# Attention and experts on one core: y of two units set in place together by eight DMA transfers, query tiles in the order 0, 3, 1, 2

## The chip, the cores and the metric

The kernel runs on one core of one Trainium2 chip. The metric is the device time of one execution in microseconds (us). Three timed executions of the kernel before gave a median of 366.78 us, from 364.02 to 367.08.

## What is computed

One layer on x of 4 batches, 512 tokens and 128 channels, all in float32: a layer norm, whose result goes into causal attention and into a layer of experts; both results are added to x.

```
xn  = layernorm(x)
kv  = (xn @ w_kv_down) @ w_kv_up            # k and v, 16 heads of 64
q   = xn @ w_q
att = softmax(where(causal, q k^T * 64**-0.5, -inf))
y   = att v                                  # per head, joined to 1024 columns
x + y @ w_out + experts(xn)
# experts: per token the best of 8 by xn @ Wg.T; of that one
#   gelu((layernorm(xn) * ln_scale + ln_bias) @ W1 + b1) @ W2 + b2
```

Float32 accuracy is reached with products of float32r parts: an operand is split in a high and a low part, and three matmuls (high x high, high x low, low x high) are added up.

## The kernel before, in words

**Units.** The attention is cut into 32 units. A unit is one pair of heads (128 columns of the 1024) of one batch. Units come in four rounds of eight: round r has the pairs 2r and 2r + 1 and goes through the four batches, so unit u belongs to pair 2(u // 8) + u % 2 and to batch u % 8 // 2. Units 2m and 2m + 1 are thus the same batch and neighbouring pairs.

**One step.** All engines run their own program, written out by hand, and meet by semaphores. In `step(u)` TensorE (lines 910 to 978) first makes the raw scores for the row maxima of unit u + 1 (`max_round`, line 881, which needs `QH`, `KH` and, by the wait on `v_q` in line 919, `QL` of unit u + 1), then the transposed scores of unit u with the maximum subtracted through the row `mrow` (`score_tile`, line 870), then the denominators and the weighted values of unit u - 1 (lines 904 to 907 and 898), then the projections of q and k of unit u + 2 (lines 840 and 846) and of v of unit u + 1 (line 855). ScalarE does the exponentials (line 483), the high parts `QH` and `KH` (lines 466 and 470) and the logarithm and exponential with which the denominators are inverted. GpSimd does the causal mask and the partial sums. VectorE finds the maxima (line 671), transposes them (`turn_blocks`, line 681), refines the inverse (lines 689 and 693), multiplies the values of unit u - 1 by it into the buffer `y_now` (`normalise`, line 701), and then makes the low parts `QL` and `KL` of unit u + 2 (lines 655 and 659), in this order.

**From y_now to yT.** The sums for y stand in PSUM in four streams of 32 partitions: head h and group c, where group 0 holds the query tiles 0 and 3 of the batch and group 1 the tiles 1 and 2 (a tile is 128 queries). A stream holds its 64 head columns as two halves a. `set_in_place(u)` on SyncE moves them to their place in `yT` (partition = column of the pair, free axis = pair, token) by eight DMA transfers, one for each h, a and c, 32 partitions by two tiles of 128. Group 0 goes to tiles 0 and 3, which lie apart; group 1 to tiles 1 and 2, which lie together. `normalise(u)` waits until those of unit u - 1 have landed (`d_y`), since there is one `y_now`.

**SyncE's queue.** Its DMAs are issued one after the other, in this order for each u: `turn(u)`, four transfers that bring the transposed maxima into `mrow` (line 269; they wait for `turn_blocks(u)` and for the scores of unit u - 1); at the two last units of a round the weights of the next round (`w_qk`, line 289, behind the last projection of k that reads the old ones; `w_v`, line 292, behind the last of v); in unit 24 `w_out`; then `set_in_place(u - 2)`, which waits for `normalise(u - 2)`. In VectorE's program `turn_blocks(u)` stands directly ahead of `normalise(u - 2)`.

**The last part.** Behind unit 31's scores TensorE transposes the normed rows `xhat` (line 1015) and the choice of the experts (line 1021), four tiles to a batch, makes the hidden layer (line 1029), and sums ten blocks for each batch (`output_block`): eight from `yT` against `w_out`, two from the experts. The result is transposed back (`output_rows`, line 1074), VectorE adds x (line 793), which SyncE has loaded again (line 305) once unit 30's probabilities are read, and SyncE writes it out (line 309), the last batch in two parts. ScalarE waits for `d_y` of a block's unit before it splits the block (line 541).

The step on TensorE, the waits that the sections below speak of among them:

```
if more:
    pe.wait_ge(a_k, u + 2)
    pe.wait_ge(v_q, u + 2)
    pe.wait_ge(v_x, 6 * u + 6)
    max_round(u + 1, 0)
pe.wait_ge(v_k, u + 1)
```

Of the kernel before, what the change touches and what calls it, by code (L numbers as in the profile page):

```python
# [22 lines left out]
P = 128  # L23
# [4 lines left out]
def attention_and_experts(nc, x, w_kv_down, w_kv_up, w_q, w_out, wg, ln_scale, ln_bias, w1, b1, w2, b2, out):  # L28
# [3 lines left out]
    DH = 64  # L32
# [13 lines left out]
    with ExitStack() as ctx:  # L46
# [61 lines left out]
        minus = sb("minus", [P, P], F32R)  # L108
        scratch = sb("scratch", [P, 512])
        rden = sb("rden", [P, 256])  # L110
        y_now = sb("y_now", [P, 512])

# [4 lines left out]
        outT = [PR[1][0][:, 0:512], PR[1][0][:, 512:1024]]  # L117
        res = [vs1[:, 0:512], scratch[:]]

# [113 lines left out]
        PARTS += [(B - 1, 0, TT // 2, rbank[1]), (B - 1, TT // 2, TT, be)]  # L233

        def source(n):
            b, r = n // BLOCKS, n % BLOCKS
            c = slice(b * T, (b + 1) * T)
            return yT[:, r, c] if r < PAIRS else gT[:, r - PAIRS, c]
# [6 lines left out]
        def _(sp):  # L245
# [25 lines left out]

            def set_in_place(u):

                p, b = 2 * (u // ROUND) + u % 2, u % ROUND // 2
                sp.wait_ge(v_n, u + 1)
                for h in range(2):
                    for a in range(2):
                        y = yT[h * DH + 32 * a:h * DH + 32 * a + 32, p, b * T:(b + 1) * T].rearrange("p (t c) -> p t c", c=P)
                        for c, tiles in enumerate((y[:, 0:4:3, :], y[:, 1:3, :])):
                            sp.dma_start(tiles, y_now[stream(h, c), a * 256:(a + 1) * 256].rearrange("p (t c) -> p t c", c=P)  # L280
                                         ).then_inc(d_y[u % 2], 16)

            for u in range(UNITS):
                turn(u)
                r = (u + 2) // ROUND
                if r < ROUNDS and u % ROUND == ROUND - 2:
                    sp.wait_ge(v_fold, 6)
                    sp.wait_ge(s_k, ROUND * r)
                    sp.dma_start(w_qk[:].bitcast(F32), w_later[:, 2 * (r - 1):2 * r, 0:4, :].bitcast(F32)).then_inc(d_wqk, 16)
                if r < ROUNDS and u % ROUND == ROUND - 1:  # L290
                    sp.wait_ge(s_v, ROUND * r)
                    sp.dma_start(w_v[:].bitcast(F32), w_later[:, 2 * (r - 1):2 * r, 4:6, :].bitcast(F32)).then_inc(d_wv, 16)
                if u == ROUND * (ROUNDS - 1):
                    sp.wait_ge(d_wqk, 16 * (ROUNDS - 1))
                    sp.wait_ge(d_wv, 16 * (ROUNDS - 1))
                    sp.dma_start(wout_sb.rearrange("p (r c) -> p r c", c=C),
                                 w_out.rearrange("(r p) c -> p r c", p=P)).then_inc(d_late, 16)
                if u > 1:
                    set_in_place(u - 2)

            set_in_place(UNITS - 2)
            sp.wait_ge(s_l, UNITS - 1)
            sp.wait_ge(s_y, UNITS - 1)
            for b in range(B):
                sp.dma_start(x_again[b].rearrange("p (t c) -> p t c", c=C), x_v[:, b * TT:(b + 1) * TT, :]).then_inc(d_xa[b], 16)
            set_in_place(UNITS - 1)
            for n, (b, t0, t1, _) in enumerate(PARTS):
                sp.wait_ge(v_o, n + 1)
                sp.dma_start(out_v[:, b * TT + t0:b * TT + t1, :],
                             res[b % 2][:, t0 * C:t1 * C].rearrange("p (t c) -> p t c", c=C)).then_inc(d_out[b % 2], 16)  # L310
            for i in range(2):
                sp.wait_ge(d_out[i], 16 * sum(b % 2 == i for b, _, _, _ in PARTS))

# [112 lines left out]
        def _(act):  # L426
# [106 lines left out]
            def split_high(n):  # L533
# [5 lines left out]
                else:  # L539
                    u = ROUND * (r // 2) + 2 * b + r % 2  # L540
                    act.wait_ge(d_y[u % 2], 128 * (u // 2 + 1))
                nc.scalar.activation(RING[n % len(RING)][0], source(n), ACT.Copy).then_inc(a_hi, 1)
# [23 lines left out]
        def _(dve):  # L566
# [129 lines left out]
            def normalise(u):  # L696
                dve.wait_ge(v_r2, u + 1)
                dve.wait_ge(s_y, u + 1)
                if u > 0:
                    dve.wait_ge(d_y[(u - 1) % 2], 128 * ((u + 1) // 2))  # L700
                nc.vector.scalar_tensor_tensor(out=y_now[:].rearrange("p (a q) -> p a q", a=2),  # L701
                                               in0=bl[:].rearrange("p (a q) -> p a q", a=2), scalar=-1.0,
# [78 lines left out]
            for n in range(G * B + 4, B * BLOCKS + BLOCKS):  # L781
                if n < B * BLOCKS:
                    split_low(n)
                if n % BLOCKS == BLOCKS - 1 and n > BLOCKS:

                    for part, (b, t0, t1, src) in enumerate(PARTS):
                        if b == n // BLOCKS - 1:
                            dve.wait_ge(s_o, part + 1)
                            if b >= 2:
                                dve.wait_ge(d_out[b % 2], 16)  # L790
                            dve.wait_ge(d_xa[b], 16)
                            c = slice(t0 * C, t1 * C)
# [4 lines left out]
        def _(pe):  # L797
# [212 lines left out]
            for b in range(B):  # L1010
# [3 lines left out]
                for j in range(TT):  # L1014
                    last = nc.tensor.transpose(tb[b][:, j * P:(j + 1) * P], xhat[:, b * TT + j, :], ident[:])
                last.then_inc(p_xhatT, 1)
            pe.wait_ge(v_pick, 2)
            for b in range(B):
                pe.wait_ge(a_xhatT, b + 1)
                for j in range(TT):  # L1020
                    last = mm(tb[b][0:AGAIN + E, j * P:(j + 1) * P], pick2[:, b * TT + j, :], ident_r[:],
                              start=True, stop=True)
# [98 lines left out]
```

## Time and profile before

| what | value |
|---|---|
| median of three timed executions | 366.78 us (364.02 to 367.08) |
| the profiled execution | 364.89 us |
| its span, from the first to the last instruction | 362.8 us |
| mean granted clock of TensorE | 0.979 |
| busy share of TensorE, VectorE, ScalarE, GpSimd | 93%, 81%, 58%, 60% |

All rows come from the one profiled execution, and their times count from the start of its span. Its own time is the span and some 2 us around it. An engine's row in the timeline gives the start and the duration in us; a bracket behind it is the time for which the engine stood idle before, with what ended it. The rows of SPq are DMA issues: their duration is that of the issue on SyncE's queue, not of the transfer. A busy TensorE is not one at its peak, because matmuls overlap; how far apart its units start says more.

### The profile page before, as it was taken

Reading aid. Unit: us, or ns where it says so; the run is one execution under the profiler, and the core shown is the slowest. Engines: PE = TensorE matmul, PEld = TensorE weight load, DVE = VectorE, ACT = ScalarE, POOL = GpSimd, SP = SyncE. Lnnn points to the kernel's source line nnn. Section 1 sums busy time; section 2 is a strip of 40 time slices with the busy share of each in tenths; the row PEclk is TensorE's granted clock in tenths of the full one; section 3 lists DMA queues with packets and bytes.
Section 4 is the critical chain, followed back from the end, with each engine's and each line's share of the span. In section 5 each row is a group of like instructions: output and inputs, shape, how many; then the busy total and the mean of one; then the engine's idle time right before and its main releaser. Section 6 shows DMA issues by size and latency. Waiting matters only on the chain.

```text
span 362.8 us, 10830 instructions
## 1 busy us (share of the span) xinstructions
PE 339.2 (93%) x4104; PEld 275.0 (76%) x4104; DVE 292.6 (81%) x828; ACT 210.0 (58%) x435; POOL 218.0 (60%) x371
## 2 busy tenths in 40 slices
PE   1898898999999999999999999999999999999995
PEld 1494787788778888888788888887788888766784
DVE  5947887788778888888788888877888889498995
ACT  1721665566556666655555556665556565786871
POOL 5010688777666667667666767766667667731441
PEclk9975999999999999999999999999999999999999
DMA  7200001112211111122111111223111111141001
GB/s 252 77 0 2 0 11 38 32 35 86 60 32 39 35 28 39 29 85 60 33 36 34 31 31 32 89 62 90 31 32 31 31 37 34 37 135 28 29 29 58
DMA packets 28998, 17.16 MB, mean 47 GB/s; under 512 B 6890, under 2 KB 27540, under 8 KB 28948
## 3 DMA queue, kind: packets, MB, share of 16 engines
q1 hardware_dynamic: 28804, 16.42, 16.1%
q8 instruction: 32, 0.52, 0.6%
q14 instruction: 18, 0.15, 0.1%
q10 hardware_dynamic: 144, 0.07, 0.1%
HBM read 4.54 MB, written 1.05 MB: 15 GB/s over the span
## 4 chain that ended last, share of the span: by engine, by line
PE 84%; DVE 4%; ACT 3%; issue 3%; DMA 2%; POOL 2%; SPq 1%; DVEq 0%; POOLq 0%
PE st L870 22%; PE st L898 19%; PE by L840 8%; PE st L855 6%; PE bq L846 6%; PE by L881 4%; PE st L1063 2%; PE st L1058 2%; PE st L1057 2%; PE be L904 2%; PE be L905 2%; PE be L881 2%; DMA yT<-in_L_attn_x_dram 1%; DVE yT L607 1%; PE st L827 1%
## 5 line engine op out<-in xcount | busy, mean ns | idle before, releaser
L483 ACT ACTIVATE PR<-st 128x512 f32<-128x512 f32 (+1 forms) x192 | 87.2, 529 | 46.7 <-PE st L870 46.7
L365 POOL TENSOR_SCALAR_AFFINE_SELECT PR<-PR 128x256 f32<-128x256 f32 x128 | 49.1, 407 | 82.0 <-ACT PR L483 82.0
L898 PE MATMUL st<-PR,VS 128*32 128x128 f32 (+1 forms) x1792 | 75.9, 320 | 0.0
L898 PEld LDWEIGHTS st<-PR,VS 128*32 128x32 f32 x1792 | 56.6, 110 | 17.2 <-ACT PR L483 5.8
L369 POOL TENSOR_TENSOR PS<-PR 128x384 f32<-128x384 f32 x64 | 64.7, 1011 | 5.3
L466 ACT ACTIVATE QH<-by 128x512 fp32r<-128x512 f32 x32 | 19.2, 600 | 68.1 <-PE by L840 68.0
L375 POOL TENSOR_TENSOR PS<-PS,PR 128x256 f32<-128x256 f32 x64 | 49.0, 765 | 5.0
L870 PE MATMUL st<-QH,KH 64*128 64x512 f32 (+3 forms) x256 | 46.4, 337 | 0.1
L870 PE MATMUL st<-mrow,minus 64*128 64x512 f32 (+3 forms) x256 | 44.2, 323 | 0.7 <-DMA mrow<-mxT 0.6
L870 PE MATMUL st<-QL,KH 64*128 64x512 f32 (+3 forms) x256 | 44.2, 321 | 0.0
L870 PE MATMUL st<-QH,KL 64*128 64x512 f32 (+3 forms) x256 | 43.9, 320 | 0.0
L671 DVE CUSTOM_DVE_ANT_0 by<-by,neg_qk 128x512 f32<-128x512 f32 (+1 forms) x63 | 35.8, 568 | 6.4 <-PE bd L881 4.1
L671 DVE CUSTOM_DVE_ANT_0 bd<-bd,neg_qk 128x512 f32<-128x512 f32 x64 | 38.3, 598 | 0.2 <-PE be L881 0.2
L701 DVE SCALAR_TENSOR_TENSOR y_now<-st,scratch 128x512 f32<-128x512 f32 x32 | 22.1, 692 | 19.2 <-DMA yT<-y_now 17.8
L671 DVE DVE_READ_ACCUMULATOR2_ANT mx<- 128x1 fp32r x256 | 36.2, 142 | 0.0
L377 POOL TENSOR_TENSOR PS<-PS,PR 128x128 f32<-128x128 f32 x64 | 30.5, 477 | 5.0
L881 PE MATMUL by<-KH,QH 64*128 64x512 f32 (+1 forms) x63 | 24.1, 383 | 7.8 <-issue 5.7
L840 PE MATMUL by<-xh,w_qk 128*128 128x512 f32 x64 | 28.9, 452 | 2.4 <-DVE mx L671 1.3
L655 DVE TENSOR_TENSOR QL<-by,QH 128x512 fp32r<-128x512 f32 x32 | 22.0, 686 | 10.0 <-ACT QH L466 9.8
L870 PEld LDWEIGHTS st<-mrow,minus 64*128 64x128 f32 x256 | 26.8, 187 | 2.7 <-DMA mrow<-mxT 2.3
L671 DVE CUSTOM_DVE_ANT_0 be<-be,neg_qk 128x128 f32<-128x128 f32 (+2 forms) x65 | 27.5, 465 | 1.3 <-PE bq L881 1.3
L870 PEld LDWEIGHTS st<-QH,KL 64*128 64x128 f32 x256 | 27.1, 187 | 0.6
(247 smaller groups left out, 814.0 us busy)
## 6 DMA issues: line engine op xcount, KB each, us to landing
yT<-y_now SPq DMA_DIRECT2D x256, 32.0 KB, 1.9
mrow<-mxT SPq DMA_DIRECT2D x128, 1.0 KB
w_qk<-w_later SPq DMA_DIRECT2D x3, 512.0 KB, 3.3
yT<-in_L_attn_x_dram SPq DMA_DIRECT2D x4, 256.0 KB, 3.8
yT<-in_L_attn_w_kv_up_dram SPq DMA_DIRECT2D x4, 256.0 KB, 5.8
w_v<-w_later SPq DMA_DIRECT2D x3, 256.0 KB, 2.6
yT<-in_L_attn_w_q_dram SPq DMA_DIRECT2D x1, 512.0 KB, 6.1
w_later<-in_L_attn_w_out_dram SPq DMA_DIRECT2D x1, 512.0 KB
```

What stands on the lines that cost most here:

```text
L365: nc.gpsimd.affine_select(out=blocks, in_=blocks, compare_op=ALU.is_ge, fill=0.0, base=0, pattern=[[0, 2], [1, P]], channel_multiplier=-1) ...
L369: nc.gpsimd.tensor_tensor(PS[i][h][:, 0:384], pr[:, 128:512], pr[:, 512:896], ALU.add).then_inc(g_s1, 1)
L375: nc.gpsimd.tensor_tensor(ps[:, 128:384], ps[:, 128:384], pr[:, 1024:1280], ALU.add).then_inc(g_s1, 1)
L377: nc.gpsimd.tensor_tensor(ps[:, 256:384], ps[:, 256:384], pr[:, 896:1024], ALU.add).then_inc(g_s, 1)
L483: nc.scalar.activation(PR[i][h][:, c0:c0 + w], st[h][bank_n][:, 0:w], ACT.Exp).then_inc(a_e, 1)
L655: nc.vector.tensor_tensor(QL[i][:], by[:], QH[i][:].bitcast(F32), ALU.subtract).then_inc(v_q, 1)
L671: last = nc.vector.tensor_tensor_reduce(out=src[:, c0:c0 + w], in0=src[:, c0:c0 + w], in1=neg_qk[:, 512 - w:512], scale=1.0, scalar=-3.0e3 ...
L701: nc.vector.scalar_tensor_tensor(out=y_now[:].rearrange("p (a q) -> p a q", a=2), in0=bl[:].rearrange("p (a q) -> p a q", a=2), scalar=-1. ...
L840: last = mm(by[:], w_qk[:, k % 2, w, :], xx[:, c], start=n == 0, stop=n == 2)
L870: last = mm(st[h][bank_n][:, c0:c0 + w], left[HALF[h], kk], right[HALF[h], T - w:T], start=n == 0, stop=n == 3)
L881: last = mm(banks[h][:, c0:c0 + w], QH[i][HALF[h], j * P:(j + 1) * P], KH[i][HALF[h], 0:w], start=True, stop=True)
L898: last = mm(dst, VS[s][:, j, v0:v0 + 32], moved, start=j == 0, stop=j == 3 - c)
```

## The change

`y_now` becomes 128 x 2 x 512, a half for each unit of a couple. `set_in_place(m)` moves the units 2m and 2m + 1 at once: eight transfers of 32 partitions by two pairs by 256 tokens (64 KB) in place of sixteen of 32 KB. For this both groups of tiles must lie together in `yT`: a batch's tiles stand there as 0, 3, 1, 2, and so they do in all that is added to y later. The transposes of `xhat` and of the choice read their tiles in this order, x is reloaded in it (two transfers to a batch), and the output is put back in the right order as it is written (eight transfers for five). SyncE calls `set_in_place(m)` behind `turn(2m + 3)` and whatever weights are loaded there; `normalise(u)` waits for the couple before its own, m - 1. The second result buffer moves from `scratch` to the upper half of `VS[1]`.

```diff
--- before.py
+++ after.py
@@ -106,16 +106,16 @@
         ident_r = sb("ident_r", [P, P], F32R)
         mrow = sb("mrow", [P, 512], F32R)
         minus = sb("minus", [P, P], F32R)
-        scratch = sb("scratch", [P, 512])
+        scratch = sb("scratch", [P, 256])
         rden = sb("rden", [P, 256])
-        y_now = sb("y_now", [P, 512])
+        y_now = sb("y_now", [P, 2, 512])
 
         w_free = w_later[:].bitcast(F32).rearrange("p r w c -> p (r w c)")
         wout_sb = w_free[:, 0:PAIRS * C]
         vs0, vs1 = (v[:].rearrange("p t c -> p (t c)") for v in VS)
         x_again = [PR[0][0][:, 0:512], PR[0][0][:, 512:1024], vs0[:, 0:512], vs0[:, 512:1024]]
         outT = [PR[1][0][:, 0:512], PR[1][0][:, 512:1024]]
-        res = [vs1[:, 0:512], scratch[:]]
+        res = [vs1[:, 0:512], vs1[:, 512:1024]]
 
 
         maskT = xl[0:AGAIN + E, :]
@@ -231,6 +231,10 @@
 
         PARTS = [(b, 0, TT, rbank[b % 2]) for b in range(B - 1)]
         PARTS += [(B - 1, 0, TT // 2, rbank[1]), (B - 1, TT // 2, TT, be)]
+
+
+        ORDER = (0, 3, 1, 2)
+        HALVES = (slice(0, 4, 3), slice(1, 3))
 
         def source(n):
             b, r = n // BLOCKS, n % BLOCKS
@@ -269,16 +273,16 @@
                     sp.dma_start(mrow[0:DH + 1:DH, :].bitcast(F32).rearrange("h (j g p) -> h j g p", g=4, p=32)[:, :, g, :],
                                  mxT[32 * g:32 * g + 2, :, :]).then_inc(d_m[u % 2], 16)
 
-            def set_in_place(u):
-
-                p, b = 2 * (u // ROUND) + u % 2, u % ROUND // 2
-                sp.wait_ge(v_n, u + 1)
+            def set_in_place(m):
+
+                r, b = m // B, m % B
+                sp.wait_ge(v_n, 2 * m + 2)
                 for h in range(2):
                     for a in range(2):
-                        y = yT[h * DH + 32 * a:h * DH + 32 * a + 32, p, b * T:(b + 1) * T].rearrange("p (t c) -> p t c", c=P)
-                        for c, tiles in enumerate((y[:, 0:4:3, :], y[:, 1:3, :])):
-                            sp.dma_start(tiles, y_now[stream(h, c), a * 256:(a + 1) * 256].rearrange("p (t c) -> p t c", c=P)
-                                         ).then_inc(d_y[u % 2], 16)
+                        for c in range(2):
+                            t0 = b * T + c * 256
+                            sp.dma_start(yT[h * DH + 32 * a:h * DH + 32 * a + 32, 2 * r:2 * r + 2, t0:t0 + 256],
+                                         y_now[stream(h, c), :, a * 256:(a + 1) * 256]).then_inc(d_y[m % 2], 16)
 
             for u in range(UNITS):
                 turn(u)
@@ -295,21 +299,23 @@
                     sp.wait_ge(d_wv, 16 * (ROUNDS - 1))
                     sp.dma_start(wout_sb.rearrange("p (r c) -> p r c", c=C),
                                  w_out.rearrange("(r p) c -> p r c", p=P)).then_inc(d_late, 16)
-                if u > 1:
-                    set_in_place(u - 2)
-
-            set_in_place(UNITS - 2)
+                if u > 2 and u % 2:
+                    set_in_place(u // 2 - 1)
+
             sp.wait_ge(s_l, UNITS - 1)
             sp.wait_ge(s_y, UNITS - 1)
             for b in range(B):
-                sp.dma_start(x_again[b].rearrange("p (t c) -> p t c", c=C), x_v[:, b * TT:(b + 1) * TT, :]).then_inc(d_xa[b], 16)
-            set_in_place(UNITS - 1)
+                for c, tiles in enumerate(HALVES):
+                    sp.dma_start(x_again[b].rearrange("p (t c) -> p t c", c=C)[:, 2 * c:2 * c + 2, :],
+                                 x_v[:, b * TT:(b + 1) * TT, :][:, tiles, :]).then_inc(d_xa[b], 16)
+            set_in_place(UNITS // 2 - 1)
             for n, (b, t0, t1, _) in enumerate(PARTS):
                 sp.wait_ge(v_o, n + 1)
-                sp.dma_start(out_v[:, b * TT + t0:b * TT + t1, :],
-                             res[b % 2][:, t0 * C:t1 * C].rearrange("p (t c) -> p t c", c=C)).then_inc(d_out[b % 2], 16)
+                for c in range(t0 // 2, t1 // 2):
+                    sp.dma_start(out_v[:, b * TT:(b + 1) * TT, :][:, HALVES[c], :],
+                                 res[b % 2][:, 2 * c * C:2 * (c + 1) * C].rearrange("p (t c) -> p t c", c=C)).then_inc(d_out[b % 2], 16)
             for i in range(2):
-                sp.wait_ge(d_out[i], 16 * sum(b % 2 == i for b, _, _, _ in PARTS))
+                sp.wait_ge(d_out[i], 16 * B)
 
         @block.gpsimd
         def _(pool):
@@ -537,8 +543,8 @@
                 if r >= PAIRS:
                     act.wait_ge(v_gm, G * b + r - PAIRS + 1)
                 else:
-                    u = ROUND * (r // 2) + 2 * b + r % 2
-                    act.wait_ge(d_y[u % 2], 128 * (u // 2 + 1))
+                    m = B * (r // 2) + b
+                    act.wait_ge(d_y[m % 2], 128 * (m // 2 + 1))
                 nc.scalar.activation(RING[n % len(RING)][0], source(n), ACT.Copy).then_inc(a_hi, 1)
 
             for n in range(len(RING)):
@@ -696,9 +702,10 @@
             def normalise(u):
                 dve.wait_ge(v_r2, u + 1)
                 dve.wait_ge(s_y, u + 1)
-                if u > 0:
-                    dve.wait_ge(d_y[(u - 1) % 2], 128 * ((u + 1) // 2))
-                nc.vector.scalar_tensor_tensor(out=y_now[:].rearrange("p (a q) -> p a q", a=2),
+                m = u // 2
+                if m > 0:
+                    dve.wait_ge(d_y[(m - 1) % 2], 128 * ((m + 1) // 2))
+                nc.vector.scalar_tensor_tensor(out=y_now[:, u % 2, :].rearrange("p (a q) -> p a q", a=2),
                                                in0=bl[:].rearrange("p (a q) -> p a q", a=2), scalar=-1.0,
                                                in1=scratch[:, 0:256].unsqueeze(1).to_broadcast([P, 2, 256]),
                                                op0=ALU.mult, op1=ALU.mult).then_inc(v_n, 1)
@@ -787,8 +794,8 @@
                         if b == n // BLOCKS - 1:
                             dve.wait_ge(s_o, part + 1)
                             if b >= 2:
-                                dve.wait_ge(d_out[b % 2], 16)
-                            dve.wait_ge(d_xa[b], 16)
+                                dve.wait_ge(d_out[b % 2], 32)
+                            dve.wait_ge(d_xa[b], 32)
                             c = slice(t0 * C, t1 * C)
                             nc.vector.tensor_tensor(res[b % 2][:, c], src[:, c], x_again[b][:, c],
                                                     ALU.add).then_inc(v_o, 1)
@@ -1012,13 +1019,13 @@
                 if b == 3:
                     pe.wait_ge(a_e, 6 * UNITS - 1)
                 for j in range(TT):
-                    last = nc.tensor.transpose(tb[b][:, j * P:(j + 1) * P], xhat[:, b * TT + j, :], ident[:])
+                    last = nc.tensor.transpose(tb[b][:, j * P:(j + 1) * P], xhat[:, b * TT + ORDER[j], :], ident[:])
                 last.then_inc(p_xhatT, 1)
             pe.wait_ge(v_pick, 2)
             for b in range(B):
                 pe.wait_ge(a_xhatT, b + 1)
                 for j in range(TT):
-                    last = mm(tb[b][0:AGAIN + E, j * P:(j + 1) * P], pick2[:, b * TT + j, :], ident_r[:],
+                    last = mm(tb[b][0:AGAIN + E, j * P:(j + 1) * P], pick2[:, b * TT + ORDER[j], :], ident_r[:],
                               start=True, stop=True)
                 last.then_inc(p_maskT, 1)
 
```

SyncE's queue, first at a change of round. Before, from the `mrow` of unit 7 (rows L269) to that of unit 8; `w_v` is the weights of v of the next round, and the y rows are unit 5's, tiles 0 and 3 (2x128) and tiles 1 and 2 (256) in turn:

```order
L269 DMA mrow<-mxT 2x4x32 x4
L292 DMA w_v<-w_later 128x2x256
L280 DMA yT<-y_now 32x2x128
L280 DMA yT<-y_now 32x256
L280 DMA yT<-y_now 32x2x128
L280 DMA yT<-y_now 32x256
L280 DMA yT<-y_now 32x2x128
L280 DMA yT<-y_now 32x256
L280 DMA yT<-y_now 32x2x128
L280 DMA yT<-y_now 32x256
L269 DMA mrow<-mxT 2x4x32 x4
```

The same stretch of the changed kernel, from the `mrow` of unit 6 to those of units 8 and 9:

```order
L273 DMA mrow<-mxT 2x4x32 x4
L293 DMA w_qk<-w_later 128x2x512
L273 DMA mrow<-mxT 2x4x32 x4
L296 DMA w_v<-w_later 128x2x256
L284 DMA yT<-y_now 32x2x256 x8
L273 DMA mrow<-mxT 2x4x32 x8
```

The y transfers of unit 4, which stood behind `w_qk`, are gone from there; those of units 4 and 5 stand together behind `w_v`. Two `mrow` groups follow with nothing between them.

Then the end of the queue. Before, the last y rows of unit 30, the reload of x (into `PR` and `VS`), the y of unit 31, and the output:

```order
L280 DMA yT<-y_now 32x2x128
L280 DMA yT<-y_now 32x256
L305 DMA PR<-in_L_attn_x_dram 128x4x128 x2
L305 DMA VS<-in_L_attn_x_dram 128x4x128 x2
L280 DMA yT<-y_now 32x2x128
...
L280 DMA yT<-y_now 32x256
L309 DMA out_dram<-VS 128x4x128
L309 DMA out_dram<-scratch 128x4x128
L309 DMA out_dram<-VS 128x4x128
L309 DMA out_dram<-scratch 128x2x128 x2
```

The changed kernel, from the y of units 28 and 29 to the end:

```order
L284 DMA yT<-y_now 32x2x256 x8
L309 DMA PR<-in_L_attn_x_dram 128x2x128 x4
L309 DMA VS<-in_L_attn_x_dram 128x2x128 x4
L284 DMA yT<-y_now 32x2x256 x8
L315 DMA out_dram<-VS 128x2x128 x8
```

The reload has moved ahead of unit 30's y, which now goes with unit 31's; reload and output are in pieces of two tiles.

## Rows read from the trace of the kernel before

**Rows 1.** The page, busy time of TensorE and the chain that ended last

```profile
PE 339.2 (93%) x4104; PEld 275.0 (76%) x4104; DVE 292.6 (81%) x828; ACT 210.0 (58%) x435; POOL 218.0 (60%) x371
...
PE 84%; DVE 4%; ACT 3%; issue 3%; DMA 2%; POOL 2%; SPq 1%; DVEq 0%; POOLq 0%
```

**Rows 2.** List of waits: engine, line, releaser, us in total, times, longest

```profile
DVE y_now L701 <- DMA yT<-y_now: 17.8, 17, 1.7
...
PE by L881 <- issue: 5.7, 10, 0.9
```

**Rows 3.** Timeline of TensorE, first matmul of a unit: start, duration, [idle before]

```profile
60.32 0.46 PE L881 MATMUL by<-KH,QH 64*128 64x512 f32 x1 [0.94 <-issue]
...
105.71 0.47 PE L881 MATMUL by<-KH,QH 64*128 64x512 f32 x1 [0.86 <-issue]
...
157.74 0.47 PE L881 MATMUL by<-KH,QH 64*128 64x512 f32 x1
...
166.41 0.46 PE L881 MATMUL by<-KH,QH 64*128 64x512 f32 x1
...
175.60 0.47 PE L881 MATMUL by<-KH,QH 64*128 64x512 f32 x1 [0.58 <-issue]
...
281.34 0.47 PE L881 MATMUL by<-KH,QH 64*128 64x512 f32 x1 [0.37 <-issue]
```

**Rows 4.** Timeline of VectorE, line 701 (`normalise`)

```profile
94.84 0.69 DVE L701 SCALAR_TENSOR_TENSOR y_now<-st,scratch 128x512 f32<-128x512 f32 x1 [1.37 <-DMA yT<-y_now]
...
104.32 0.69 DVE L701 SCALAR_TENSOR_TENSOR y_now<-st,scratch 128x512 f32<-128x512 f32 x1 [1.60 <-DMA yT<-y_now]
...
112.23 0.69 DVE L701 SCALAR_TENSOR_TENSOR y_now<-st,scratch 128x512 f32<-128x512 f32 x1
...
164.74 0.69 DVE L701 SCALAR_TENSOR_TENSOR y_now<-st,scratch 128x512 f32<-128x512 f32 x1 [0.52 <-DMA yT<-y_now]
...
174.21 0.69 DVE L701 SCALAR_TENSOR_TENSOR y_now<-st,scratch 128x512 f32<-128x512 f32 x1 [1.32 <-DMA yT<-y_now]
...
234.97 0.69 DVE L701 SCALAR_TENSOR_TENSOR y_now<-st,scratch 128x512 f32<-128x512 f32 x1 [0.86 <-DMA yT<-y_now]
...
244.20 0.69 DVE L701 SCALAR_TENSOR_TENSOR y_now<-st,scratch 128x512 f32<-128x512 f32 x1 [1.40 <-DMA yT<-y_now]
...
262.32 0.69 DVE L701 SCALAR_TENSOR_TENSOR y_now<-st,scratch 128x512 f32<-128x512 f32 x1 [1.17 <-DMA yT<-y_now]
```

**Rows 5.** Timeline of SyncE's queue: start, time of the issues together, line, count

```profile
110.66 2.25 SPq L269 DMA_DIRECT2D mrow<-mxT  x4
112.95 5.16 SPq L280 DMA_DIRECT2D yT<-y_now  x8
...
166.39 0.67 SPq L292 DMA_DIRECT2D w_v<-w_later  x1
167.11 5.74 SPq L280 DMA_DIRECT2D yT<-y_now  x8
```

**Rows 6.** DMA issues with sizes and landing, and the tile `y_now` (ns of an issue)

```profile
yT<-y_now SPq DMA_DIRECT2D x256, 32.0 KB, 1.9
...
w_qk<-w_later SPq DMA_DIRECT2D x3, 512.0 KB, 3.3
...
w_v<-w_later SPq DMA_DIRECT2D x3, 256.0 KB, 2.6
...
L280 SPq DMA_DIRECT2D yT<-y_now x256: 557/608/1548, 51.7 to 329.6; - x128
...
DMA to landing us min/median/max: 1.8/1.9/3.7
```

**Rows 7.** Timeline of SyncE's queue, last y transfers and last output

```profile
324.62 5.58 SPq L280 DMA_DIRECT2D yT<-y_now  x8
...
360.03 0.89 SPq L309 DMA_DIRECT2D out_dram<-scratch  x2
```

## Prediction, made before the changed kernel was run

> **What bounds the kernel now.** I read the page first. TensorE is busy 93% of the span and makes up 84% of the chain that ended last [rows 1], so time is to be had only where TensorE stands still. Next the list of waits [rows 2]. The largest wait with a DMA behind it is VectorE's: 17.8 us in 17 waits, line 701 (`normalise`) for the transfer that empties `y_now`. TensorE itself has 5.7 us in ten gaps ahead of line 881, the first matmul of a unit. To see whether the one makes the other I read the timeline of both. TensorE's units start 8.67 us apart (157.74 to 166.41) when nothing disturbs them, and 9.19 apart before 175.60, where the gap is 0.58 [rows 3]. In that unit VectorE had waited 1.32 us at 174.21; one unit earlier it waited 0.52, and TensorE lost nothing [rows 4]. The link is `QL`, which VectorE computes behind `normalise` and which TensorE's line 881 needs. A wait of up to 1.32 - 0.52 = 0.80 us is therefore covered (the lost 0.52 is 9.19 - 8.67), and what lies above it reaches TensorE one for one. A second unit bears this out: a wait of 1.60 at 104.32 stands with a gap of 0.86 at 105.71, of which 0.06 is there in every unit [rows 3, 4].
>
> Why does the transfer land late? SyncE's queue shows it [rows 5]. It issues four `mrow` transfers in 2.25 us and eight `yT<-y_now` transfers in 5.16 us, together 7.4 of the 8.67 us of a unit, whatever they carry. At a change of round it also issues `w_v`, not before 166.39, and the y transfers behind it start 2.3 us later than their data allow. With only 1.3 us to spare per unit such a delay takes several units to wear off. Late in the loop the waits hold themselves up: y starts 0.72 us after its `normalise` (112.23 to 112.95), however late that is, takes 5.2, and lands up to 3.7 us after its last issue, so that the next `normalise` is late again [rows 4, 5, 6].
>
> What is to be had: ten gaps of 5.7 us (0.94 the first, 0.37 the last), less 0.06 in each, 5.1 us [rows 2, 3].
>
> **The change part by part.** *Half the y transfers.* 128 issues go, of a median 608 ns [rows 6] (645 from start to start: 5.16 / 8 [rows 5]). On SyncE that is 128 x 0.645 = 83 us, all beside TensorE, worth only what the late landings cost. Odd units no longer wait, since the transfer they ask for has already been waited for by the even unit ahead. An even unit waits for the pair before it. Call N the time at which `normalise` of an odd unit starts. The next even one is ready at N + 8.67, and TensorE loses nothing until N + 9.47. The pair's issues start at N + 0.72 (112.23 to 112.95), end 5.16 later, and the last lands 1.9 - 0.65 = 1.25 after that: N + 7.1 [rows 4, 5, 6]. So an ordinary pair has 2.3 us in hand, and as it only comes every second unit, a lateness is not passed on. The stalls of the first units and of the last round should go.
>
> *Size of one transfer.* Each carries 64 KB where it carried 32. The trace has none of that shape. Its issue: from below 2.25 / 4 = 0.56 from start to start (`mrow`, 1 KB), from above 0.67 + 0.04 (`w_v`, 256 KB in one) [rows 5]; both forms of y (64 runs of 512 B, 32 of 1 KB) fall in 557 to 612 but for a few, so I take 0.645 as now. Eight then need 4.5 to 5.7 us. Its landing: `w_v` lands in 2.6 us and `w_qk`, with 256 KB more, in 3.3 [rows 6], which is 0.09 us for 32 KB. Between nothing and 0.7, I take 0.1.
>
> By the Trainium skill, "DMA: Bandwidth & Descriptors", section "Anatomy of one DMA", the fixed 2 us of a transfer is mostly completion latency, and the issuing sequencer's part is some 50 ns (written of GpSimd's path). The trace agrees on the latency (1.9) and not on the issue: here it is 0.6 us of SyncE for each [rows 5, 6]. By that page the removed issues would be worth 8 x 0.05 = 0.4 us per unit and the change would give about nothing; by the rows they are all of the 5.1 that late landings cost.
>
> *What stays: the changes of round.* In the odd unit there `w_v` is still ahead of the pair. It is issued at N + 2.17 (166.39, with N = 164.74 - 0.52 = 164.22), the pair starts at N + 2.9 (167.11) and ends at N + 8.05 with 5.16, or N + 8.6 with the 5.74 seen there [rows 4, 5]. It lands 1.25 later at best, N + 9.3 (no loss), and as the old rows show otherwise: 174.21 is N + 10.0, a loss of 0.5; 244.20, with N = 234.97 - 0.86 = 234.11, is N + 10.1, a loss of 0.6; 104.32, with N = 94.84 - 1.37 = 93.47, is N + 10.85, a loss of 1.4, or 0.8 if the landing moves with TensorE's own earlier start of 0.55. With 0.1 for the bytes the three sum to 0.0 at best and 2.8 at worst. I take 0.6 each, 1.8, nearest to the two rows that had no loss of their own ahead of them.
>
> *Wait of `normalise`.* It is the same semaphore wait on the same engine; queued behind it are `QL` and `KL` of VectorE, which TensorE waits for. Odd ones pass at once. It adds nothing beside the losses above.
>
> *Order of the query tiles.* The transposes of lines 1015 and 1021 read other columns, in the same number and shape: nothing, and below nothing there is no way either.
>
> *The last part.* The reload of x is eight issues of 128 KB instead of four of 256, and no longer behind unit 30's y. It costs SyncE about 4 x 0.55 us more, while the last y starts as now, at 324.62, when its `normalise` is done [rows 7]; it stores two units then, and they are first read after 340 us. Output goes out in eight issues for five. The three added ones belong to batches 0 to 2; batch 2's ends about 0.4 us later, still before the last pair at 360.03 [rows 7], which stays two issues of 128 KB. I take nothing; if one issue got in the way it would cost 0.4. `res[1]` moves to another buffer: nothing.
>
> **Sum.** 5.1 - 1.8 = 3.3 us off, from at best 5.1 to at worst 1.9 (stalls left 2.8, tail 0.4). The profiled execution took 364.89 us (its span 362.8 and 2.1 around it), so the sum is 361.6. The three timed runs have their median at 366.78, 1.9 above it. The same 3.3 off the median gives 363.5. I do not know which of the two the next runs will resemble and name the middle, 362.5.
>
> **The rivals.**
> *Half of it stays.* The late landings come less from the queue than from a slow landing of the last transfer (up to 3.7 us), which then meets every even unit. For it: to the wait of 1.17 at 262.32, in the last round, where no weights are in the queue, only a long landing fits [rows 4]. Against: an even unit would have to land 2.3 us later than the ordinary sum. The ten gaps by unit: those ahead of even ones are 3.3 us; with 0.1 more for each of seven, 4.0 stays, 1.1 goes: 363.8 beside the profiled 364.89.
> *More than the sum.* Runs of 366.8 may be slower because they have more of these very stalls. Then all 5.1 go, and no loss is left at the changes of round: 359.8 beside 364.89, and 361.7 beside the median.
> *Hidden anyway.* TensorE loses the time at line 881 to something that only goes with the wait (`KH`, which ScalarE makes at the same moment). Then 364.9. Against: the gap follows the wait less 0.80 in each unit I compared.
> *Slower.* The issue time grows with the runs in a transfer. From start to start it would have to pass 0.94 us (9.47 - 0.72 - 1.25 = 7.5 us for eight) before ordinary pairs cost anything. At 1.2 us, twice of now, eight take 9.6, the pair lands at N + 11.6, and 15 even units lose 2.1 each: 32 - 5 = 27 slower, 392. Against: 0.67 for the 256 KB of `w_v`. A few such issues are there (max 1548 ns) [rows 6], but singly.
>
> **How the numbers follow.** A measurement of this kernel tells about 1%, 3.65 us, from no change. Chances: my sum 0.62, half stays 0.17, more 0.11, hidden 0.06, slower 0.04. The sum lies at 0.9% and so has a little under half of its chance beyond 1%, 0.28; with the larger gain and the slower base runs this makes 0.42 for faster. Half-stays and hidden and the rest of the sum are within 1%: 0.53. Slower 0.05. The range goes from the larger gain at the low base (359.8) to half-stays at the high one (366.78 - 1.1 = 365.7).
>
> **What would show it.** SyncE's queue with 128 y issues of about 0.6 us; `normalise` waiting in few units, and never in odd ones; TensorE's gaps ahead of line 881 down from ten to about three, right after each `w_v`, 0.3 to 0.9 us each; unit starts 8.67 apart elsewhere, all through the last round; y landing about 2.0 us after issue. I am wrong if issues of 64 KB take clearly longer than 0.7, if even units outside the changes of round show waits above 0.8, or if a wait for `mrow` or `KH` takes the place of the old gap.

## The result and the profile after

The changed kernel takes 364.58 us in the median of 20 executions (362.81 to 367.33), the kernel before 366.62 in the median of 20 (364.02 to 368.47). The ratio is 0.9948, with a 95% interval of 0.9923 to 0.9974: 2.0 us less, between 1.0 and 2.8. A second set of runs, beside other executions of the kernel before, gave 0.9942 (0.9918 to 0.9966). That is faster, and not by 1%. The forecast was 362.5, 4.3 below the median shown then, twice what the change gives.

The profiled execution of the changed kernel took 366.38 us, longer than the one of before (364.89). Its page shows why this does not speak of the change [answers to rows 1]:

```profile
span 364.0 us, 10709 instructions
...
PE 343.1 (94%) x4104; PEld 278.6 (77%) x4104; DVE 294.7 (81%) x828; ACT 210.0 (58%) x435; POOL 217.9 (60%) x371
...
PEclk9965599999999999999999999999999999999999
...
PE 84%; DVE 5%; ACT 3%; issue 3%; POOL 2%; DMA 2%; SPq 1%; DVEq 0%; POOLq 0%
```

The row PEclk gives TensorE's granted clock in 40 slices of 9.1 us, in tenths of full speed. It is low in the third to fifth slices, before the loop: 9965599, where the trace of before reads 9975999. The clock stood at 0.50, the lower of its two levels (1.2 and 2.4 GHz), from 23 to 45 us in the one and from about 24 to 36 us in the other. Start-up and loop (the columns are start and end, length, busy time and instructions of TensorE, its weight loads, VectorE, ScalarE and GpSimd, then granted clock, DMA share and GB/s), the changed kernel and then the kernel before:

```profile
0.00:54.00 54.00, 42.31 (x262) 31.65 (x265) 35.00 (x129) 22.00 (x45) 17.15 (x51) 0.78 0.18 56
54.00:313.00 259.00, 254.16 (x3580) 212.90 (x3575) 217.06 (x646) 154.02 (x327) 182.06 (x305) 1.00 0.17 44
```

```profile
0.00:51.00 51.00, 39.05 (x268) 28.49 (x270) 34.83 (x130) 21.96 (x45) 16.93 (x49) 0.87 0.19 59
51.00:312.00 261.00, 253.43 (x3560) 212.18 (x3562) 215.03 (x645) 154.02 (x327) 182.31 (x306) 1.00 0.16 44
```

The granted clock is 0.78 against 0.87 in the first stretch, 1.00 in both loops. The start-up was 3.6 us longer (the first full-length unit begins at 54.31, not at 50.74). The loop is where the change acts: from there to the start of the last unit, 28 units on (299.58, before 298.74), it is 245.27 us where it was 248.00.

The waits, the starts of the units and `normalise` (line 708 now) answer to [rows 2 to 4]. The waits:

```profile
DVE y_now L708 <- DMA yT<-y_now: 5.0, 3, 1.9
PE by L888 <- issue: 2.7, 3, 1.1
```

TensorE's first matmul of a unit, in all three places with a gap:

```profile
107.41 0.47 PE L888 MATMUL by<-KH,QH 64*128 64x512 f32 x1 [1.12 <-issue]
177.36 0.47 PE L888 MATMUL by<-KH,QH 64*128 64x512 f32 x1 [0.68 <-issue]
247.58 0.46 PE L888 MATMUL by<-KH,QH 64*128 64x512 f32 x1 [0.93 <-issue]
```

VectorE's `normalise`, two of the three waits and the unit behind the first:

```profile
95.51 0.69 DVE L708 SCALAR_TENSOR_TENSOR y_now<-st,scratch 128x512 f32<-128x512 f32 x1
106.02 0.69 DVE L708 SCALAR_TENSOR_TENSOR y_now<-st,scratch 128x512 f32<-128x512 f32 x1 [1.86 <-DMA yT<-y_now]
113.93 0.69 DVE L708 SCALAR_TENSOR_TENSOR y_now<-st,scratch 128x512 f32<-128x512 f32 x1
...
175.97 0.69 DVE L708 SCALAR_TENSOR_TENSOR y_now<-st,scratch 128x512 f32<-128x512 f32 x1 [1.42 <-DMA yT<-y_now]
```

Seventeen waits have become three, all in the even unit behind `w_v`, and ten gaps have become three. The gap is again the wait less the cover of 0.80 us, plus the usual 0.06: 1.86 gives 1.12 and 1.42 gives 0.68. SyncE's queue, at that change of round and in an ordinary couple [rows 5], and the y transfers [rows 6]:

```profile
97.65 0.65 SPq L296 DMA_DIRECT2D w_v<-w_later  x1
98.34 5.58 SPq L284 DMA_DIRECT2D yT<-y_now  x8
104.03 10.48 SPq L273 DMA_DIRECT2D mrow<-mxT  x8
114.64 5.13 SPq L284 DMA_DIRECT2D yT<-y_now  x8
```

The row of 10.48 us holds two groups of four, with a pause between them. The tile `y_now`:

```profile
L284 SPq DMA_DIRECT2D yT<-y_now x128: 590/597/1694, 61.6 to 331.0; - x128
...
DMA to landing us min/median/max: 2.0/2.0/3.3
```

An issue of 64 KB takes 597 ns, not more than one of 32 KB (608), and lands in 2.0 us instead of 1.9.

### The profile page after: what moved, and what is told of

Its sections match the earlier page's. It is cut to its first block, busy times and chain, and to the rows that moved or that the text cites. A ratio compares the mean times of both kernels' runs of the same rounds, so it can differ in the third digit from the quotient of the medians.

```text
span 364.0 us, 10709 instructions
## 1 busy us (share of the span) xinstructions
PE 343.1 (94%) x4104; PEld 278.6 (77%) x4104; DVE 294.7 (81%) x828; ACT 210.0 (58%) x435; POOL 217.9 (60%) x371
## 4 chain that ended last, share of the span: by engine, by line
PE 84%; DVE 5%; ACT 3%; issue 3%; POOL 2%; DMA 2%; SPq 1%; DVEq 0%; POOLq 0%
PE st L877 22%; PE st L905 19%; PE by L847 8%; PE bq L853 6%; PE st L862 6%; PE by L888 4%; PE st L1070 2%; PE st L1065 2%; PE st L1064 2%; PE be L911 2%; PE be L912 2%; PE be L888 1%; PE st L834 1%; DMA yT<-in_L_attn_x_dram 1%; DVE yT L613 1%
## 5 line engine op out<-in xcount | busy, mean ns | idle before, releaser
L383 POOL TENSOR_TENSOR PS<-PS,PR 128x128 f32<-128x128 f32 x64 | 29.5, 460 | 5.0
L877 PEld LDWEIGHTS st<-QL,KH 64*128 64x128 f32 x256 | 27.6, 190 | 0.2
```

Source lines behind the costliest of these rows:

```text
L383: nc.gpsimd.tensor_tensor(ps[:, 256:384], ps[:, 256:384], pr[:, 896:1024], ALU.add).then_inc(g_s, 1)
L877: last = mm(st[h][bank_n][:, c0:c0 + w], left[HALF[h], kk], right[HALF[h], T - w:T], start=n == 0, stop=n == 3)
```

## The experiments

Three figures stand for each trace: the 28 units of the loop, the stretch behind them (from the last unit's start to the end of the span), and the gaps ahead of a unit's first matmul. The loop ran at full clock in all of them but one, so its length does not depend on the start-up.

**More traces of both kernels.** Unchanged copies.

> The kernel before, once more, for a second trace. From the start of the unit that begins near 51 us to the last start (28 units) the first trace has 248.0 us, which is 5.2 over 28 x 8.67 = 242.8. Theory (the late landings are the rule): 246 to 249 again, about ten gaps ahead of line 881. Rival (the first trace was a bad one, and the kernel before loses less as a rule, so the change has less to win): under 245.

> A third trace of the kernel before. Its 28 units took 248.0 and 249.3 us so far, the changed kernel's 245.3 and 245.9, which is 3.1 between the means, and with 0.3 lost behind the last unit 2.8; the timed executions at the same clock are only 1.8 apart. Theory A (the traces seen so far lose more in the kernel before than an ordinary execution): 247.5 or less. Theory B (the loop is as seen, and the difference is lost again elsewhere): 248 to 249.5.

> A fourth trace of the kernel before, for the same: 247.5 or less by theory A, 248 to 249.5 by theory B.

> The changed kernel once more. Theory: 28 units in 245.3 us within 0.5, gaps only in the three units behind w_v (0.6 to 1.1 us each), whatever the clock of the first 50 us is; the executions differ by TensorE's clock in the start-up, so the total is 363 to 367. Rival (the loop itself varies from run to run): the 28 units differ by over 1 us from 245.3.

> A third trace of the changed kernel. Theory A: 245.3 to 246.2, all of its loss over 242.8 in the three units behind w_v. Theory B the same; if it is 246.5 or more, the changed kernel's ordinary loss at the changes of round is larger than seen, up to the 2.6 us wait of the second trace at each.

> A fourth trace of the changed kernel: 245.3 to 246.2, as for the third.

The 28 units of the kernel before took 248.00, 249.33, 247.66 and 248.56 us, in the mean 248.4; of the changed kernel 245.27, 245.89, 246.02 and 246.03, in the mean 245.8. Of the two new traces of before, 248.56 is as theory B has it and 247.66 falls between the two theories, nearer to A; the mean of the four bears out B, and the first trace was an ordinary one. The difference is 2.6 us. The stretch behind is 64.1 in all four of before (64.01 to 64.11) and 64.4 in all four of after (64.31 to 64.42). Net 2.3, inside the interval of the timed runs. The changed kernel's losses stand in the same three units each time. The largest was in the second trace, `normalise` and TensorE:

```profile
92.33 0.69 DVE L708 SCALAR_TENSOR_TENSOR y_now<-st,scratch 128x512 f32<-128x512 f32 x1
103.57 0.69 DVE L708 SCALAR_TENSOR_TENSOR y_now<-st,scratch 128x512 f32<-128x512 f32 x1 [2.62 <-DMA yT<-y_now]
```

```profile
104.97 0.47 PE L888 MATMUL by<-KH,QH 64*128 64x512 f32 x1 [1.88 <-issue]
```

2.62 less the cover of 0.80 is 1.82, and 1.88 less the usual 0.06 is 1.82.

**w_v behind y.** The load is issued from another place in SyncE's program:

```diff
-                if r < ROUNDS and u % ROUND == ROUND - 1:
-                    sp.wait_ge(s_v, ROUND * r)
-                    sp.dma_start(w_v[:].bitcast(F32), w_later[:, 2 * (r - 1):2 * r, 4:6, :].bitcast(F32)).then_inc(d_wv, 16)
...
                 if u > 2 and u % 2:
                     set_in_place(u // 2 - 1)
+                if r < ROUNDS and u % ROUND == ROUND - 1:
+                    sp.wait_ge(s_v, ROUND * r)
+                    sp.dma_start(w_v[:].bitcast(F32), w_later[:, 2 * (r - 1):2 * r, 4:6, :].bitcast(F32)).then_inc(d_wv, 16)
```

> The changed kernel, w_v issued behind the pair's y transfers instead of ahead of them. Theory (what is left of the stalls is only w_v's place in the queue): no wait of normalise for y_now, no gap ahead of line 888, 28 units in 243.0 us, 2.2 to 2.6 below the changed kernel, ratio to the kernel before about 0.988. Rival A (w_v now comes too late for line 862 in the first unit of a round): gaps ahead of line 862 of 0.5 us or more, 28 units at 244 or above. Rival B (the long landing is from the y transfers themselves): waits of 0.5 us and more stay, 245.

The ratio is 0.9894 (0.9849 to 0.9939), the median 361.22. In the loop no wait of `normalise` for `y_now` and no gap ahead of line 888 is left; 28 units took 243.48 us, 2.3 below the changed kernel's mean. Rival A was right once: at the last change of round the weights came 0.5 us late.

```profile
PE st L862 <- DMA w_v<-w_later: 0.5, 1, 0.5
```

So what the changed kernel still loses is `w_v`'s place in the queue, and nothing of the y transfers themselves.

**w_v from ScalarE's queue.** The load goes from SyncE's program (not shown) to ScalarE's:

```diff
                 step(u, u % ROUND)
+                if u % ROUND == ROUND - 2:
+                    r = (u + 2) // ROUND
+                    act.wait_ge(v_fold, 6)
+                    act.wait_ge(s_v, ROUND * r)
+                    act.dma_start(w_v[:].bitcast(F32), w_later[:, 2 * (r - 1):2 * r, 4:6, :].bitcast(F32)).then_inc(d_wv, 16)
```

> The changed kernel with w_v issued from ScalarE's queue, behind its copy of the last values of a round. Theory (only SyncE's queue is short): no wait for y_now and none for w_v, 28 units in 242.9 us, 2.4 to 3.0 below the changed kernel and 0.5 below the one with w_v behind y; ratio to the kernel before 0.987. Rival (the issue, 0.6 us on ScalarE, delays the exponentials by as much as it saves): a gap of 0.3 us or more ahead of TensorE's next use of the probabilities in three units, 244 or above.

28 units took 242.45 us, 8.66 for each, with no gap at all. ScalarE's timeline shows that the issue falls into a pause that was there:

```profile
96.18 0.60 ACT L479 ACTIVATE VS<-st 128x512 f32<-128x512 f32 x1
96.24 0.69 ACTq L528 DMA_DIRECT2D w_v<-w_later  x1
97.63 1.09 ACT L486 ACTIVATE PR<-st 128x512 f32<-128x512 f32 x2 [0.85 <-PE st L879]
```

The exponentials still wait 0.85 us for TensorE. The rival is out: no gap of 0.3 us follows in TensorE, and the loop is 0.45 us shorter than was expected. The median is 361.25, the ratio 0.9902 (0.9865 to 0.9939). By the loop this is the best version, 3.3 us below the changed kernel and 5.9 below the one before; the timed runs do not tell it from the one with `w_v` behind y. The stretch behind the loop is 64.09 here, with the same eight outputs.

**The order of the tiles alone.** The changed kernel with one `y_now` of 512 columns and

```diff
-                            sp.dma_start(yT[h * DH + 32 * a:h * DH + 32 * a + 32, 2 * r:2 * r + 2, t0:t0 + 256],
-                                         y_now[stream(h, c), :, a * 256:(a + 1) * 256]).then_inc(d_y[m % 2], 16)
+                            sp.dma_start(yT[h * DH + 32 * a:h * DH + 32 * a + 32, p, t0:t0 + 256],
+                                         y_now[stream(h, c), a * 256:(a + 1) * 256]).then_inc(d_y[u % 2], 16)
```

for each unit, with the waits and the queue of before.

> The changed kernel's tile order, reload and output, but y set in place unit by unit as before (256 transfers of 32 KB, one y_now). Theory (the order itself moves nothing in the loop): 28 units in 248 to 249.5 us and about ten gaps, as in the kernel before. The stretch from the last unit's start to the end of the span, 64.1 us in both traces of the kernel before and 64.4 in those of the changed one, is 64.4 if the eight outputs or the code's new length do it, and 64.1 if it is the couple's last transfer. Rival (transfers into tiles that lie together land sooner and bring part of the gain): under 247.

28 units took 247.73 us, inside the four traces of before though 0.3 under the expected 248, with eight gaps, and the ratio is 0.9989 (0.9961 to 1.0017): the order by itself gives nothing that these runs tell from zero. The stretch behind is 64.35, so the 0.3 us are not the couple's last transfer. Since the run with `w_v` on ScalarE's queue has eight outputs too and 64.09, they are not the outputs either. The last outputs [answers to rows 7] start at the same distance from the last unit in both kernels, 360.03 - 298.74 and 360.85 - 299.58, both 61.3:

```profile
360.85 0.88 SPq L315 DMA_DIRECT2D out_dram<-VS  x2
```

So the 0.3 us lie behind the last issue, and behind its landing too, which takes 1.9 us in both. They do not go with the number of instructions in the traces, as the expectation had for a rival: 64.1 stands beside 10830 (before) and 10712 (`w_v` on ScalarE's queue), 64.4 beside 10709 (the changed kernel) and 10837 (the order alone). What makes them is open.

**Sixteen transfers in a row for a couple.** The two waits for `d_y` count to 256 a couple instead of 128 (not shown):

```diff
-                            sp.dma_start(yT[h * DH + 32 * a:h * DH + 32 * a + 32, 2 * r:2 * r + 2, t0:t0 + 256],
-                                         y_now[stream(h, c), :, a * 256:(a + 1) * 256]).then_inc(d_y[m % 2], 16)
+                            for q in range(2):
+                                sp.dma_start(yT[h * DH + 32 * a:h * DH + 32 * a + 32, 2 * r + q, t0:t0 + 256],
+                                             y_now[stream(h, c), q, a * 256:(a + 1) * 256]).then_inc(d_y[m % 2], 16)
```

> The changed kernel with each y transfer cut in two again (one unit each, 32 KB): sixteen issues in a row for a couple, 256 in all, with the couple's waits. Theory (an issue costs 0.645 us of SyncE whatever it carries, and a couple has until N + 9.47): the issues end at N + 11.0, the last lands at N + 12.3, every even unit loses 2.8 us, 28 units take 280 us within 8. Rival (what matters is how often normalise waits, not how many issues there are): 246 to 250.

It took 445.89 us, 321.1 for the 28 units. The rival (only how often `normalise` waits matters) is out, and the direction and place are as forecast, every even unit, but the loss is 78 us and not 37. The list of waits, two units' starts, and TensorE's stretches, the granted clock third from the right:

```profile
DVE y_now L709 <- DMA yT<-y_now: 71.8, 15, 6.5
```

```profile
212.14 0.76 PE L889 MATMUL by<-KH,QH 64*128 64x512 f32 x1 [5.77 <-issue]
223.37 0.47 PE L889 MATMUL by<-KH,QH 64*128 64x512 f32 x1
```

```profile
60.00:72.00 12.00, 8.68 (x122) 7.24 (x124) 7.37 (x23) 5.98 (x14) 10.59 (x19) 0.97 0.16 43
213.00:223.00 10.00, 10.00 (x117) 8.78 (x116) 6.38 (x21) 4.49 (x10) 3.95 (x8) 0.75 0.01 2
```

```profile
216.00:218.00 2.00, 2.00 (x22) 2.00 (x18) 0.89 (x6) 0.80 (x2) 0.00 (x0) 0.50 0.00 0
218.00:220.00 2.00, 2.00 (x52) 1.60 (x54) 1.39 (x6) 1.64 (x5) 1.19 (x3) 0.99 0.00 0
220.00:222.00 2.00, 2.00 (x33) 1.53 (x26) 1.52 (x3) 0.05 (x1) 1.84 (x4) 1.00 0.01 1
```

A wait is 4.8 us in the mean where 3.6 was worked out: sixteen issues take 10.9 us and not 10.3, and where `w_v` stands ahead of them the wait is 6.2 to 6.5. The fourteen gaps add up to 55.8 us. The other 23 are clock. In the stretch of the first gap, 60 to 72 us, TensorE's clock is still 0.97. Behind its stop of 5.77 us it is granted 0.50 from 212 to 218 us, then full clock again, 0.75 in the mean from 213 to 223, and the unit takes 11.2 us instead of 8.67 without any wait. The thirteen units behind such a gap take 10.0 to 11.2 us and are together 23.2 longer than 13 x 8.67.

**Two halves of y_now, transfers as before.** 256 transfers of 32 KB, unit by unit; `normalise` and the transfers use the half u % 2 of a `y_now` of 128 x 2 x 512 (not shown). The wait:

```diff
-                if u > 0:
-                    dve.wait_ge(d_y[(u - 1) % 2], 128 * ((u + 1) // 2))
+                if u > 1:
+                    dve.wait_ge(d_y[u % 2], 128 * (u // 2))
```

> The kernel before with 256 transfers of 32 KB as it was, but y_now with a half for each unit, so that normalise waits only for the transfers of the unit before the last. Theory (TensorE loses by the wait on y_now alone; SyncE's queue has room for all issues): waits at normalise gone, what is left are mrow transfers that come up to 0.3 us late behind the weights, 28 units in 243 to 244 us, 1.3 or more below the changed kernel. Rival (SyncE's queue itself is the bound, 7.4 of 8.67 us and more with the weights): gaps move to mrow (line 870) and stay at 3 us or more, 246 or above.

The ratio is 0.9898 (0.9865 to 0.9931). All waits for `y_now` are gone, yet 28 units take 245.03 us, 1 to 2 more than the theory had. The list of waits shows where they went; in the kernel before TensorE's two rows for `mrow` were 2.3 us in three waits and 0.6 in two:

```profile
PEld st L870 <- DMA mrow<-mxT: 5.6, 8, 1.6
...
PE st L870 <- DMA mrow<-mxT: 2.2, 4, 1.2
```

The rival was half right: the queue is the bound as soon as y no longer is, for 2.2 us. Still, a second half of the buffer and a later wait alone, with no transfer merged, give the loop 0.8 us less than the whole rearrangement does.

**Two halves, and w_v from ScalarE's queue.** Both edits above.

> Transfers of 32 KB unit by unit as in the kernel before, two halves of y_now, and w_v issued from ScalarE's queue. In the run with two halves alone the loss of 2.3 us over 28 units had moved to mrow, late behind y and weights. Theory (SyncE's queue is full, with 1.3 us to spare per unit, and each extra load makes mrow late): the losses at the changes of round go, the one of the first units (0.5) and one for w_out (up to 0.5) stay, 28 units in 243.5 us. Rival (mrow comes late for its own landing): 245.

28 units took 244.04 us where 243.5 was expected, ratio 0.9898 (0.9861 to 0.9935). The losses at the changes of round are gone, and the one of w_out too. A single one is left, in the first units, where `mrow` is queued behind the y transfers of unit 0; it is 0.95 us where 0.5 was expected.

**Clock and time.** Both kernels' executions spread over 4 us and more. Time and mean granted clock of TensorE go together: a line through 45 executions of the kernel before falls 2.0 us for 0.01 of clock, one through 32 of the changed kernel 2.4. At a clock of 0.979 the lines give 365.5 and 363.6, which is 1.8 us for the change. Lines through 6 and 11 executions give 361.2 both for `w_v` on ScalarE's queue and for the two halves with it.

## Why the prediction was right or wrong

*What bounds the kernel, and the link from the wait to TensorE: right.* The 0.80 us of cover hold in every trace of the changed kernel (2.62 makes 1.82) and even for the long waits of the sixteen issues (4.07 comes with a gap of 3.32), and no loss was found in the loop that had another cause than SyncE's queue: with it relieved the 28 units take 242.45.

*Issue and size of a 64 KB transfer: right.* 597 ns where 608 stood, landing 0.1 us later, as taken. "557 to 612 but for a few" was read too narrowly: one issue in each eight of y took about 650 ns in the kernel before, and some took over 1 us. The Trainium skill's 50 ns for the issuing sequencer ("DMA: Bandwidth & Descriptors", section "Anatomy of one DMA"), written of GpSimd's path, does not fit this queue: it issues a y transfer in 0.6 us, and the sixteen issues in a row show the price of that.

*Odd units do not wait, ordinary couples have time: right.* No wait in an odd unit, and none above 0.4 us in an even one outside the changes of round, in four traces.

*What the late landings cost before, 5.1 us: right.* The mean of four traces is 248.4 less 28 x 8.67 = 242.8, which is 5.6.

*What stays at the changes of round: mis-sized.* "I take 0.6 each, 1.8": the gaps, less 0.06 each, sum to 2.6, 3.1, 3.2 and 3.4 us, 3.0 in the mean and in three of the four traces beyond the worst I had, 2.8. The second change cost 0.6, as taken. It is above all the first change, line 104.32 in [rows 4], that I priced too low. I allowed for a landing that moves with TensorE (0.8 instead of 1.4) and then took the price of the two others for it. It cost 1.1, 1.8, 1.5 and 1.7. The third cost 0.9, 0.7, 1.2 and 1.1, 0.3 to 0.4 more than 0.6 in the mean. The landing at the first change did not move forward. SyncE's queue in the second trace of the changed kernel, where N is 92.33:

```profile
95.16 5.56 SPq L284 DMA_DIRECT2D yT<-y_now  x8
100.82 2.23 SPq L273 DMA_DIRECT2D mrow<-mxT  x4
```

The tile `y_now` there, from 94 to 104 us, with the start of the first and the last issue and the landings:

```profile
L284 SPq DMA_DIRECT2D yT<-y_now x8: 586/596/644, 95.2 to 100.1; - x8
...
DMA to landing us min/median/max: 2.0/2.1/3.3
```

The pair starts at N + 2.8, as worked out, but its last issue, begun at 100.1, needs 3.3 us, and `normalise` runs at 103.57, N + 11.2. The DMA queues from 99 to 105 us:

```profile
q8 instruction: 1, 0.02, 1.0%
```

One packet of instructions of 16 KB passes there, 1.0% of 16 engines and 6 us, which is 1 us of one engine. In steps of half a microsecond the trace shows it between 101.0 and 101.5, while the last issues are under way; the six before them land in 2.0 to 2.1 us. At the second change of the same trace the packet passes between 168.0 and 168.5, the four transfers issued from 166.4 to 168.4 land in 2.5 to 2.8 us and the four behind them in 2.0 to 2.1. With `w_v` behind y it passes at 102.0, when all eight have landed, in at most 2.1. So late landings go with the packet; that it holds the y transfers up is likely and was not tried.

*The last part: 0.3 us lost where I took nothing.* It was within the 0.4 kept as a bound, but it is not the price of an issue as I had it: the last output is issued 61.3 us behind the last unit's start in both kernels.

*The time: the larger error.* The loop gives 2.6, less 0.3 is 2.3, where the sum said 3.3: 5.6 to be had for 5.1, 3.0 left for 1.8, and 0.3 for nothing. On top of that I set the sum of one execution (361.6) and the one off the median (363.5) side by side and named the middle, 362.5. That credits the change with 1.0 us that belongs to the spread of the executions, much of which goes with the clock of the start-up, at which I had not looked. So the change of 4.3 that was forecast is 3.3 of the sum and 1.0 of a base taken from another execution. Against the median of before, 363.5 was what my own sum gave, and the measured 364.58 is 1.1 from it. The time lies in the range, 359.8 to 365.7, but the range spans both bases and says little of the change.

*The rivals.* "Half stays" is as near in its size (1.1 of gain) as the sum is (3.3), with 2.0 to 2.3 measured, and its 363.8 is near the measured time only by luck of the low base; its mechanism is out: what stays is at the changes of round alone. "More" is out, since each trace keeps its three losses, and so is "hidden", since the gaps go with the wait. "Slower" was tried by its price: with 10.9 us for the issues of a couple, above its point of 7.5, ordinary couples wait as described, and it is dearer than it was priced, because the clock falls too. Of the signs, all came but one: the gaps behind `w_v` were to be 0.3 to 0.9 us and are 0.6 to 1.9.

## What to carry to other kernels

Count what a queue issues per step against the length of the step: at 0.6 us each, whatever the size, twelve issues left 1.3 of 8.67 us, and one more load made waits for several steps. Merging transfers, a second buffer and moving one load to the queue of an engine with a pause each helped here: merging left 3.0 us, the second buffer 2.2, and merging with the load moved none. On top of the 2.6 us of the whole rearrangement, the place of three loads gave 3.3. What their place gives alone, in the kernel before, was not tried. Work a gain out against one base, by stretches that run at the same clock, and leave the spread of the start-up out of it.

## What the runs showed of the hardware

The start-up's granted clock differs from one execution to the next, 0.78 and 0.87 of full over the first 50 us in the two traces above, and the total goes with the mean clock by 2.0 to 2.4 us for each 0.01, as much as the whole change. In a loop at full clock, TensorE's granted clock fell behind each of fourteen gaps of 3.15 to 5.8 us: behind one of 5.77 it stood at 0.50 (1.2 GHz) for some 6 us, from 212 to 218, and the units behind them took up to 11.2 us for 8.67. Gaps of up to 1.9 us did not bring it down. And a change of 0.3 us behind the last output, the same in all traces of one kernel, has no row that explains it. Transfers of y of 64 KB land in 2.0 us, and in the stretches above in 2.4 to 3.3 where a 16 KB packet of instructions passes while they are under way.
